# DLRM tower with a two-layer CIN on one core: one ring of five PSUM banks for both product stages

### What is the reference?

```python
def _cin_layer(x_prev, x0, W, b):
    return jnp.einsum('bik,bjk,hij->bhk', x_prev, x0, W) + b[None, :, None]
e = jnp.stack([tbl_f[ids[:, f]] for f in range(26)], axis=1)
x1 = _cin_layer(e, e, W1, b1)
x2 = _cin_layer(x1, e, W2, b2)
z = jnp.sum(jnp.concatenate([x1, x2], axis=1), axis=-1)
h = jnp.concatenate([z, dense_ctx], axis=1)
h = jnp.maximum(h @ W_top1 + b_top1, 0.0)
h = jnp.maximum(h @ W_top2 + b_top2, 0.0)
y = h @ W_top3
```

### Which lines change?

The five banks of C1 and C2 become one list. Group u of a tile (C1 is 0 to 7, C2 is 8 to 15) uses bank u mod 5, and a group waits until the group that last used its bank has been copied out. Two pairs of semaphores become one pair, since the sixteen groups are made and copied in one order. Z of one layer moves to bank 2 of the ring, half of the first MLP layer stays in bank 1. The dense part of the first MLP layer now waits for thirteen copies of its tile, where it waited for the eight of C1. No operation on data is added, removed or given another shape or order.

```diff
--- before.py
+++ after.py
@@ -162,23 +162,25 @@
         A2 = sb("A2", [128, N1 // 128, N2])
         Y = W2T[0:1, 0:B // H, :].rearrange("p l h -> p (l h)")
 
-        pC2 = [bank("pC2a"), bank("pC2b")]
-        pC1 = [bank("pC1a"), bank("pC1b"), bank("pC1c")]
+        pC = [bank(f"pC{b}") for b in range(5)]
 
 
         pX, pY, pZ = bank("pX"), bank("pY"), bank("pZ")
 
-        Z = [pC1[0][:, 0:TILE], pZ[:, 0:TILE]]
-        H1 = [pX, pX, pC1[1], pC1[1]]
+        Z = [pC[2][:, 0:TILE], pZ[:, 0:TILE]]
+        H1 = [pX, pX, pC[1], pC[1]]
         H2 = [pY[:, 0:TILE], pX[:, 0:TILE]]
         Y_ROW = pY[0:1, TILE:2 * TILE]
 
-        def c_bank(banks, j):
-            return banks[j % len(banks)]
-
-        def before(banks, j):
-
-            return len(banks) if j >= len(banks) else QUADS + j - max(i for i in range(QUADS) if i % len(banks) == j)
+        GROUPS = 2 * QUADS
+
+        def c_bank(u):
+            return pC[u % len(pC)]
+
+        def emptied_before(t, u):
+            if u >= len(pC):
+                return GROUPS * t + u - len(pC) + 1
+            return GROUPS * (t - 1) + max(v for v in range(GROUPS) if v % len(pC) == u) + 1
 
         ids_first = sem("ids_first")
         ids_loaded = sem("ids_loaded")
@@ -200,10 +202,8 @@
         xt_ready = sem("xt_ready")
         bd_ready = sem("bd_ready")
         p_ready = sem("p_ready")
-        c2_done = sem("c2_done")
-        c1_done = sem("c1_done")
-        c2_out = sem("c2_out")
-        c1_out = sem("c1_out")
+        c_done = sem("c_done")
+        c_out = sem("c_out")
         g_stored = sem("g_stored")
         g_back = sem("g_back")
         z_psum = sem("z_psum")
@@ -222,7 +222,7 @@
         prep1 = [("m", [l]) for l in range(F)]
         prep2 = [("tw", g) for g in four(SLOTS)]
         prep = prep1 + prep2
-        BANKS1 = [*pC2, *pC1, pX, pY, pZ]
+        BANKS1 = [*pC, pX, pY, pZ]
         BANKS2 = [pX, pY, pZ]
         N_PREP1 = len(prep1)
         N_PREP = len(prep)
@@ -250,7 +250,7 @@
             def repack(t, begin=False):
 
 
-                sp.wait_ge(c1_out, QUADS * (t + 1))
+                sp.wait_ge(c_out, GROUPS * t + QUADS)
                 sp.dma_start(packed.rearrange("(l r) b -> r l b", r=G1_PAIRS),
                              CS[0:G1_PAIRS, C1_AT:C1_AT + L1 - 1, :]).then_inc(g_stored, 16)
                 sp.dma_start(crossed[0:NBF * A].rearrange("(l r) b -> r l b", r=A),
@@ -405,7 +405,7 @@
                     nc.vector.transpose(XT[s][:, :, u:v].rearrange("p i f -> p f i"), E[:, s, u:v]).then_inc(xt_ready, 1)
                     dve.wait_ge(xt_ready, len(CHUNKS) * t + c + 1)
                     if c == 0 and not begin:
-                        dve.wait_ge(c2_done, QUADS * (t - 1))
+                        dve.wait_ge(c_done, GROUPS * (t - 1))
                     for q in range(Q):
                         r = slice(K * q, K * q + K)
                         last = nc.vector.tensor_copy(BD[s][r, :, q, u:v], XT[s][r, :, u:v])
@@ -464,15 +464,15 @@
             def tile(t):
 
                 for j in range(QUADS):
-                    act.wait_ge(c1_done, QUADS * t + j + 1)
+                    act.wait_ge(c_done, GROUPS * t + j + 1)
                     nc.scalar.copy(CS[0:G1_ROWS, C1_AT:CSLOTS, Q * QUAD * j:Q * QUAD * (j + 1)].rearrange("p l b -> p b l"),
-                                   c_bank(pC1, j)[0:G1_ROWS, 0:QUAD * Q * L1].rearrange("p (b l) -> p b l", l=L1)
-                                   ).then_inc(c1_out, 1)
+                                   c_bank(j)[0:G1_ROWS, 0:QUAD * Q * L1].rearrange("p (b l) -> p b l", l=L1)
+                                   ).then_inc(c_out, 1)
                 for j in range(QUADS):
-                    act.wait_ge(c2_done, QUADS * t + j + 1)
+                    act.wait_ge(c_done, GROUPS * t + QUADS + j + 1)
                     nc.scalar.copy(CS[0:G2_ROWS, 0:L2, Q * QUAD * j:Q * QUAD * (j + 1)].rearrange("p l b -> p b l"),
-                                   c_bank(pC2, j)[0:G2_ROWS, 0:QUAD * Q * L2].rearrange("p (b l) -> p b l", l=L2)
-                                   ).then_inc(c2_out, 1)
+                                   c_bank(QUADS + j)[0:G2_ROWS, 0:QUAD * Q * L2].rearrange("p (b l) -> p b l", l=L2)
+                                   ).then_inc(c_out, 1)
 
 
             def z_rows(t):
@@ -546,23 +546,23 @@
 
                 for i in range(NB):
                     j = i // QUAD
-                    if i % QUAD == 0 and not (begin and s == 0 and j < len(pC1)):
-                        pe.wait_ge(c1_out, QUADS * t + j + 1 - before(pC1, j))
+                    if i % QUAD == 0 and not (begin and s == 0 and j < len(pC)):
+                        pe.wait_ge(c_out, emptied_before(t, j))
                     at1 = Q * L1 * (i % QUAD)
-                    mm = nc.tensor.matmul(c_bank(pC1, j)[0:G1_ROWS, at1:at1 + Q * L1].rearrange("p (q l) -> p q l", l=L1),
+                    mm = nc.tensor.matmul(c_bank(j)[0:G1_ROWS, at1:at1 + Q * L1].rearrange("p (q l) -> p q l", l=L1),
                                           P[s][:, i, 0:G1_ROWS], BD[s][:, i, :, T:L2], start=True, stop=True)
                     if i % QUAD == QUAD - 1:
-                        mm.then_inc(c1_done, 1)
+                        mm.then_inc(c_done, 1)
                 pe.wait_ge(p_ready, t + 1)
                 for i in range(NB):
                     j = i // QUAD
-                    if i % QUAD == 0 and not (begin and s == 0 and j < len(pC2)):
-                        pe.wait_ge(c2_out, QUADS * t + j + 1 - before(pC2, j))
+                    if i % QUAD == 0:
+                        pe.wait_ge(c_out, emptied_before(t, QUADS + j))
                     at2 = Q * L2 * (i % QUAD)
-                    mm = nc.tensor.matmul(c_bank(pC2, j)[0:G2_ROWS, at2:at2 + Q * L2].rearrange("p (q l) -> p q l", l=L2),
+                    mm = nc.tensor.matmul(c_bank(QUADS + j)[0:G2_ROWS, at2:at2 + Q * L2].rearrange("p (q l) -> p q l", l=L2),
                                           P[s][:, i, G1_ROWS:PCOLS], BD[s][:, i, :, :], start=True, stop=True)
                     if i % QUAD == QUAD - 1:
-                        mm.then_inc(c2_done, 1)
+                        mm.then_inc(c_done, 1)
 
             def z_mm(d, slot, moving, **flags):
                 return nc.tensor.matmul(Z[d], TW[0:moving.shape[0], slot, :], moving, **flags)
@@ -575,11 +575,11 @@
             def z_and_mlp1(t):
 
 
-                pe.wait_ge(c1_out, QUADS * (t + 1))
+                pe.wait_ge(c_out, GROUPS * t + 13)
                 for c in range(N1 // 128):
                     mm1(c, A1d, densT[:, bass.ds(t * TILE, TILE)], start=(c % 2 == 0), stop=False)
 
-                pe.wait_ge(c2_out, QUADS * (t + 1))
+                pe.wait_ge(c_out, GROUPS * (t + 1))
                 for l in range(F):
                     z_mm(1, l, CS[0:G2_ROWS, l, :], start=(l == 0), stop=False)
```

### Where does the old version spend its time?

How to read it: one execution, slowest core, us unless ns; L and a number is a source line. 1 busy time by engine, 2 the same in 40 slices (tenths; PEclk the granted TensorE clock), 3 DMA queues, 4 the chain that set the end, 5 groups by cost and what they waited for, 6 DMA issues and landing times.

```text
span 307.9 us, 5590 instructions
## 1 busy us (share of the span) xinstructions
PE 254.1 (83%) x2057; PEld 228.6 (74%) x2057; DVE 154.2 (50%) x643; ACT 138.4 (45%) x237; POOL 208.3 (68%) x214
## 2 busy tenths in 40 slices
PE   0499789099999989956999399959996699949997
PEld 0144288088998988956989398949895698939895
DVE  7769399994507380457109350558045711844000
ACT  1066568160495178121951168025822195108803
POOL 5777778877777777777777777777777777740000
PEclk9999979769999999995999779997999599978999
DMA  6600004030134014301340005200430033000500
GB/s 226 222 14 13 13 15 95 10 97 15 15 83 112 13 15 106 88 13 15 71 123 13 12 13 136 55 13 13 109 83 13 13 89 103 13 11 8 157 1 1
DMA packets 28384, 17.13 MB, mean 56 GB/s; under 512 B 4402, under 2 KB 27826, under 8 KB 28243
## 3 DMA queue, kind: packets, MB, share of 16 engines
q1 hardware_dynamic: 21714, 13.54, 16.0%
q0 software_dynamic: 6656, 3.42, 7.1%
HBM read 11.83 MB, written 5.12 MB: 55 GB/s over the span
## 4 chain that ended last, share of the span: by engine, by line
POOL 65%; issue 21%; PE 9%; DMA 1%; ACT 1%; POOLq 1%; DVE 0%
POOL E L296 65%; PE pZ L568 3%; PE pC2a L562 1%; PE pY L615 1%; ACT CS L473 1%; PE pX L615 1%; DMA E<-in_tbl,ids_now 1%; PE pC1a L552 1%; PE pC1b L552 1%; DMA ids_all<-in_ids 1%; PE pX L572 1%; PE pC1b L572 0%; POOLq L111 0%; PE pC1c L552 0%; PE pY L624 0%
## 5 line engine op out<-in xcount | busy, mean ns | idle before, releaser
L296 POOL DMA_INDIRECT E<-in_tbl,ids_now x156 | 152.1, 975 | 47.5 <-issue 47.5
L296 POOL DMA_INDIRECT E<-in_tbl,ids_all x52 | 55.5, 1067 | 17.6 <-issue 15.5
L568 PE MATMUL pZ<-CS,arena 124*128 124x128 f32 x416 | 48.6, 277 | 0.0
L568 PEld LDWEIGHTS pZ<-CS,arena 124*128 124x128 f32 x416 | 47.1, 192 | 1.0
L405 DVE STREAM_TRANSPOSE XT<-E 128x448 f32<-128x448 f32 (+2 forms) x12 | 8.5, 709 | 62.1 <-DMA E<-in_tbl,ids_now 54.3
L405 DVE STREAM_TRANSPOSE arena<-E 128x448 f32<-128x448 f32 (+2 forms) x12 | 8.4, 702 | 57.3 <-DMA E<-in_tbl,ids_now 53.3
L615 PE MATMUL pY<-arena,A 128*128 128x128 f32 x64 | 15.3, 383 | 24.0 <-DVE arena L405 14.0
L473 ACT COPY CS<-pC2a 124x432 f32<-124x432 f32 x32 | 28.9, 903 | 9.7 <-PE pC2a L562 9.7
L421 DVE TENSOR_TENSOR arena<-arena 128x32 f32<-128x32 f32 (+6 forms) x104 | 33.2, 394 | 0.1
L421 DVE TENSOR_TENSOR P<-XT 128x32 f32<-128x32 f32 (+6 forms) x104 | 33.1, 394 | 0.1
L615 PEld LDWEIGHTS pY<-arena,A 128*128 128x128 f32 x64 | 12.6, 276 | 25.0 <-DVE arena L405 14.6
(11 more groups left out here) (104 smaller groups left out, 455.4 us busy)
## 6 DMA issues: line engine op xcount, KB each, us to landing
packed<-CS SPq DMA_DIRECT2D x8, 510.0 KB
arena<-packed SPq DMA_DIRECT2D x8, 448.0 KB
E<-in_tbl,ids_now POOLq DMA_INDIRECT x156, 2.4
W2T<-in_cw SPq DMA_DIRECT2D x1, 1664.0 KB, 9.6
A<-in_w_top SPq DMA_DIRECT2D x2, 512.0 KB, 8.8
E<-in_tbl,ids_all POOLq DMA_INDIRECT x52, 2.4
crossed<-CS SPq DMA_DIRECT2D x8, 84.0 KB
arena<-crossed SPq DMA_DIRECT2D x8, 63.0 KB
```

Source lines behind the costliest of these rows:

```text
L296: nc.gpsimd.indirect_dma_start(out=E[:, s, f, :], out_offset=None, in_=tables[f], in_offset=bass.IndirectOffsetOnAxis(ap=i.bitcast(U32), a ...
L568: return nc.tensor.matmul(Z[d], TW[0:moving.shape[0], slot, :], moving, **flags)
```

### How fast was the old version?

| | |
|---|---|
| time, median of 3 (lowest to highest) | 308.2 us (307.42 to 308.77) |
| the profiled execution | 309.68 us |
| its span in the profile | 307.9 us |
| mean granted TensorE clock | 0.928 of full speed |
| busy: PE / PEld / DVE / ACT / POOL | 254.1 / 228.6 / 154.2 / 138.4 / 208.3 us |
| chain that ended last, by engine | POOL 65%, issue 21%, PE 9%, ACT 1% |
| C2 copies, ACT L473 (two groups of 32) | 28.9 + 28.9 us busy, 903 and 904 ns each |
| C1 copies, ACT L468, pC1a (24) | 15.8 us busy, 660 ns each |

### What was predicted before the run?

The prediction took GpSimd's 208 gathers as the bound until about 274 us, then TensorE and ScalarE bound to each other in the last tile's C2. Sum: 308.2 - 1.05 = 307.1 us, range 306.1 to 308.1.

### Faster or slower?

Change in run time: -0.41%.

The kernel with the ring takes 307.46 us (median of 20 runs; before, 308.54 us beside it). The ratio is 0.9959, with a 95% interval of 0.994 to 0.9977: 0.4% faster, by 0.7 to 1.9 us.

The account below looks back on a forecast made before the run.

Parts of the forecast that it names:

- the gain to the last tile alone: C2 of tiles 0 to 6: TensorE's gain becomes longer waits for fields; only the last tile, without gathers behind it, moves the end.
- the term: C2 of the last tile: eight groups at 0.89 us take 7.1 us, not 8.17, removing 1.05 us from the path to Z.
- The time forecast: Whole kernel: 308.2 - 1.05 = 307.1 us, 0.35% less, range 306.1 to 308.1.
- its starting point: Whole kernel before the change: taken as 308.2 us, from which 1.05 us is subtracted.
- The likeliest case: Whole kernel: a change within 0.5%, chance 0.72; faster by over 0.5% had 0.22, slower 0.06.
- the wait for thirteen copies: Last tile, behind C2: met in time, since the thirteenth copy ends about 2.6 us ahead of the last.
- the data that return from DRAM: Last tile: store and read-back are over by about 294 us, ahead of use at 298.5, so take back no gain.
- The clock, the rival: Last tile's C1: 1.2 GHz persists, groups take 1.0 us not 0.53, about 2.8 us more, 309.9 us; slower had 0.06.

### Why was the prediction right?

- **The main cause.** With two banks for the second product stage (C2), TensorE had to wait for the copy of two groups back at every second group. It loses about 0.36 us each time: the pairs of groups are 2.10 us apart, and two groups without a stop take 1.74. Three such stops, in the last tile alone, are the measured gain: C2 there went from 8.17 to 7.05 us, from its first matmul to that of the MLP row behind it, and the kernel became 0.4% (0.7 to 1.9 us) faster. That it is how far TensorE may run ahead of the copies was shown from both sides: C2 on three banks of its own, without a ring, took 0.9936 of the time before (0.99 to 0.9972), and the ring with TensorE held two groups ahead in C2 took 1.0006 (0.9987 to 1.0025).
- **Which tiles count.** The prediction gave the gain to the last tile alone, since GpSimd's gathers set the pace before it. That was right. Over the whole kernel the 7.0 us of stops went away and the wait for fields grew by 6.9 us, and TensorE got the fields of the last tile no sooner than before (274.56 against 274.13 us). With half of the gathers, where TensorE sets the pace, the same ring brought 8.1 us (272.26 to 264.18) and not 1.
- **The size of the term.** 1.05 us were forecast for C2, from 8 groups at 0.89 us. The groups ran at 0.87 us, and 1.12 us were saved; the medians of the whole kernel are 1.08 us apart (308.54 and 307.46). The time forecast, 307.1 us, is 0.36 us below the measured one, and nearly all of that is its starting point, 308.2 us, where the kernel before ran at 308.54 beside the ring. The likeliest case was a change within 0.5%, and 0.41% was measured; its interval, 0.23 to 0.6%, reaches a little over that bound.
- **Taking back the gain behind C2.** The forecast said that neither the wait for thirteen copies nor the data that return from DRAM would delay Z. The dense matmuls of the MLP began 0.53 us behind their predecessor as before, and Z began 1.61 us behind the MLP row as before (290.76 us, 0.6 us after the last copy). Its 52 + 6 + 16 matmuls ran without a gap; the data from DRAM were back by about 292.2 us, ahead of their use at 296.9.
- **The clock, the rival.** The forecast feared that a longer pause ahead of the last tile would keep TensorE at 1.2 GHz through C1, for 2.8 us. It didn't come so. From TensorE's first matmul behind the last pause to C2 took 8.63 us before (granted clock 0.70), 7.54 with the ring (0.81), 9.08 with three banks for C2 (0.66) and 8.63 with the ring held back (0.70). These lie 1.5 us apart, more than the effect, and one profile of each kernel can't tell chance from cause there. But each of the four profiles has five such ways, one behind each pause ahead of tiles 3 to 7. They took 8.38 us on average before and 8.47 with the ring held back, 8.28 with the ring and 8.54 with three banks: 8.43 us for the two kernels with stops, 8.41 for the two without, while the single ways go from 7.54 to 9.08. So the 1.09 us by which the ring's profile is ahead on its last way is chance as far as these twenty ways show, and the 1.8 us between the two profiled spans shouldn't be read as the ring's gain. A clock effect of a few tenths of a microsecond isn't excluded; that stays open.
- The Trainium skill, page "Perfetto Trace Analysis", section "Optimization Strategy", says that one and the same gap repeating on the engine that should be saturated can mean too few buffers in SBUF or PSUM. The trace agrees: the gap of 0.28 to 0.30 us recurs at each return to a bank of C2 and is gone with a third bank. The same sentence speaks of the engine that should be saturated. With all gathers TensorE isn't that engine until the last tile, and there closing the same gaps brings 1 us; with half of them it is, and they bring 8 us.

### What carries over to other kernels?

When TensorE and the engine that empties its banks have nearly the same pace (here 0.87 us a group on either side), two banks are too few. A bank's round trip is 2.10 us here (1.13 to write the group, 0.91 to copy it, 0.06 between them), while two groups take 1.74 us, and TensorE stops for the difference once each pair. Three groups take 2.61 us, more than the round trip, so a third bank closes the gap, after which further banks have no stop left to remove; look for one that another stage leaves idle just then. What it is worth is the number of stops on the stretch that no slower engine covers, so count them there and not over the kernel.

### What did the runs show of the hardware?

The way back to the full TensorE clock is a source of scatter as large as this change. Each of the four kernels with all gathers restarts TensorE at a granted clock of 0.5 after the pauses of 3.6 to 6.9 us ahead of tiles 3 to 7. From the first matmul behind the pause over the second MLP layer and C1 to C2, the same work took (in us):

| kernel | tile 3 | tile 4 | tile 5 | tile 6 | tile 7 |
|---|---|---|---|---|---|
| before | 8.63 | 8.79 | 7.73 | 8.12 | 8.63 |
| ring | 7.94 | 8.31 | 8.67 | 8.93 | 7.54 |
| three banks for C2 | 8.00 | 8.19 | 8.60 | 8.85 | 9.08 |
| ring, held two groups ahead | 8.69 | 8.95 | 7.78 | 8.31 | 8.63 |

With half of the gathers TensorE has no such pauses, the clock stays at 1.00 from 110 to 230 us, and the same work takes 6.12 to 6.15 us in tiles 1 to 7. So each restart at the low clock costs 1.4 to 3.0 us here, and the last one is on the path to the end.

The gathers are a second source. TensorE got the fields of the last tile at 274.13 us before, 274.56 with the ring, 274.25 with three banks and 272.89 with the ring held back: 1.7 us apart, though all four have the same 208 gathers with the same 63.1 us of pauses between them. Behind C2 all four need 16.9 to 17.0 us. Eighteen of the twenty runs of the ring lie between 305.7 and 309.37 us; how much of that is the clock's and how much the gathers' wasn't isolated.

The Trainium skill, page "Perfetto Trace Analysis", section "Matmul Optimizations", says that matmuls should run back to back in batches since the engine's power follows its use; the granted clock of 1.00 against 0.91 to 0.93 in the window from 110 to 230 us with all gathers agrees.
